# A selective-scan and mixture-of-experts layer: the pairwise add goes from VectorE to TensorE, and two TensorE evacuations move ahead of exponentials

**Profiler page.** How to read it: one execution, slowest core, us unless ns; L and a number is a source line. 1 busy time by engine, 2 the same in 40 slices (tenths; PEclk the granted TensorE clock), 3 DMA queues, 4 the chain that set the end, 5 groups by cost and what they waited for, 6 DMA issues and landing times.

```text
span 4608.2 us, 68657 instructions; the slowest of 8 cores (4544.6 to 4608.2 us)
## 1 busy us (share of the span) xinstructions
PE 2585.3 (56%) x17024; PEld 1890.9 (41%) x17024; DVE 2393.5 (52%) x3045; ACT 2026.0 (44%) x4233; POOL 262.1 (6%) x386
## 2 busy tenths in 40 slices
PE   2104756564665656566565656556565665756565
PEld 1103534353443434344453435344443543535343
DVE  0205374554747455474745547474544746455483
ACT  1204362544536353453625345363534536353452
POOL 0100010101001010100101010010101001010100
PEclk9557877787777878787677867777776677677766
DMA  7795333333433334343433434343333433343342
GB/s 113 109 111 142 124 124 116 127 117 113 140 104 124 126 118 131 103 144 95 128 120 120 126 106 145 97 133 118 124 118 104 134 110 124 115 128 117 113 129 82
DMA packets 329916, 549.66 MB, mean 119 GB/s; under 512 B 20457, under 2 KB 170090, under 8 KB 324530
## 3 DMA queue, kind: packets, MB, share of 16 engines
q1 hardware_dynamic: 319554, 473.49, 32.9%
q0 software_dynamic: 9968, 71.77, 8.2%
HBM read 557.31 MB, written 46.47 MB: 131 GB/s over the span
## 4 chain that ended last, share of the span: by engine, by line
PE 34%; ACT 21%; DMA 17%; issue 13%; DVE 7%; another core or an unknown queue 5%; POOL 2%; DVEq 0%; SPq 0%; ACTq 0%; POOLq 0%
PE P L259 32%; ACT dA L817 8%; DMA sb_in<-blob_in 5%; DMA sb_w<-blob_w 4%; DMA sb_out<-blob_out 3%; ACT scrb L939 3%; ACT L939 2%; DMA x_f<-x_t 2%; DMA sb_cd<-blob_cd 2%; POOL delta L697 1%; ACT xzh L580 1%; PE P L526 1%; DVE h_b L846 1%; DMA bc_dram<-bcB 1%
## 5 line engine op out<-in xcount | busy, mean ns | idle before, releaser
L817 ACT ACTIVATE dA<-delta,A_neg 128x256 f32<-128x256 f32 x2048 | 858.3, 496 | 718.9 <-DVE fixt L829 682.1
L846 DVE TENSOR_TENSOR_SCAN h_b<-dA,carry,dBx 128x1024 bf16<-128x1024 f32 x480 | 1128.3, 2351 | 84.0 <-DVE dA L842 83.7
L259 PE MATMUL P<-xn_b,sb_w 128*128 128x256 bf16 x4096 | 670.9, 336 | 704.1 <-ACT scrb L939 568.9
L259 PEld LDWEIGHTS P<-xn_b,sb_w 128*128 128x128 bf16 x4096 | 472.7, 118 | 897.4 <-issue 763.4
L259 PE MATMUL P<-scrb,sb_w 128*128 128x256 bf16 x4096 | 505.8, 285 | 55.1 <-DMA sb_w<-blob_w 48.0
L259 PEld LDWEIGHTS P<-scrb,sb_w 128*128 128x128 bf16 x4096 | 412.1, 102 | 134.5 <-issue 72.6
L810 DVE TENSOR_TENSOR dBx<-u_b,Bb 128x4096 bf16<-128x4096 bf16 x128 | 296.3, 2315 | 227.4 <-DMA Bb<-bc_dram 225.0
L259 PE MATMUL P<-xzh,sb_cd 128*128 128x256 bf16 x1024 | 209.4, 384 | 323.1 <-ACT xzh L580 157.7
L939 ACT ACTIVATE scrb<-P,b1c 128x256 bf16<-128x256 f32 x512 | 242.7, 474 | 311.1 <-PE P L259 274.3
L259 PE MATMUL P<-xn_b,sb_in 128*128 128x256 bf16 (+1 forms) x2176 | 297.5, 297 | 143.9 <-DMA sb_in<-blob_in 73.5
L949 DVE TENSOR_TENSOR scrb<-scrb,ge_all 128x1024 bf16<-128x1024 bf16 x128 | 88.4, 690 | 537.0 <-PE P L259 273.2
(11 more groups left out here) (116 smaller groups left out, 2689.8 us busy)
## 6 DMA issues: line engine op xcount, KB each, us to landing
sb_w<-blob_w SPq DMA_DIRECT2D x512, 512.0 KB, 4.3
sb_in<-blob_in SPq DMA_DIRECT2D x256, 256.0 KB, 3.1
sb_out<-blob_out SPq DMA_DIRECT2D x128, 512.0 KB, 4.7
sb_cd<-blob_cd SPq DMA_DIRECT2D x128, 256.0 KB, 3.4
Bb<-bc_dram POOLq DMA_DIRECT2D x16, 1024.0 KB, 4.8
Cb<-bc_dram POOLq DMA_DIRECT2D x16, 1024.0 KB, 6.9
blob_w<-w_w POOLq DMA_DIRECT2D x2, 8192.0 KB, 122.1
out<-stage SPq DMA_DIRECT2D x32, 512.0 KB, 3.2
```

The costliest lines, as they stand in the source:

```text
L259: return eng.matmul(out_ap, lhsT, rhs, start=first, stop=last, skip_group_check=True)
L817: return eng.activation(sb["dA"][:, slot * 256:(slot + 1) * 256], sb["delta"][:, g * 256:(g + 1) * 256], AF.Exp, scale=sb["A_neg"][:, g * ...
L846: return eng.tensor_tensor_scan(sb["h_b"][:, q0 * 256:(q0 + 4) * 256], apv(sb["dA"], s0 * 256, [[1, 1024]]), apv(sb["dBx"], dko + q0 * 256 ...
```

**Starting point.**

| what | value |
|---|---|
| median of the runs shown | 4581.56 us |
| the profiled execution's own time | 4609.7 us |
| its span on the slowest core (core 1) | 4608.2 us |
| spans of the other cores | 4544.6 to 4592.2 us |
| granted TensorE clock, core 1 | 0.737 of full speed |
| busy: PE, DVE, ACT, POOL | 56%, 52%, 44%, 6% of the span |

**Task.**

```python
xn = _layernorm(x, axis=-1)
s = _L0_attn_ref(xn, ...)              # the scan branch
g = _silu(_L0_ffn_ref(xn, ...))        # 8 experts, two of them chosen per token, and a shared one
x = x + s * g
# in the scan branch
xz = jnp.einsum('bld,ed->ble', hidden_states, in_proj_w)     # 2048 columns: x half and z half
x = jax.nn.silu(_dwconv_same(x, conv_x_w))
z = jax.nn.silu(_dwconv_same(z, conv_z_w))
def step(h, inp):
    x_t, d_t, B_t, C_t = inp
    dA = jnp.exp(d_t[:, :, None] * A)
    h = dA * h + (d_t * x_t)[:, :, None] * B_t[:, None, :]
    y = jnp.einsum('bdn,bn->bd', h, C_t)                      # a sum over the 16 states
    return (h, y)
y = jnp.concatenate([y, z], axis=1)                           # then the output projection
```

**Patch.** It has two parts. The pairwise add `hp` is taken out, and `idents_phase` reads all 16 states in every group instead of 8 partial sums in the groups 0 to 5. In the main loop, `in_proj_phase(i, 1)` goes ahead of `scan_group(i, 0)`, and `conv_phase(i, 1)` ahead of `scan_group(i, 1)`.

```diff
@@ scan_group
             S.add("dve", fhc, reads=("h", "Cb", dk), writes=(dk,), tag="hc%d.%d" % (i, g))
-            if g < GSPLIT:
-                def fps(eng, dko=dko):
-                    ev = apv(sb["dBx"], dko, [[512, 8], [1, 256]])
-                    od = apv(sb["dBx"], dko + 256, [[512, 8], [1, 256]])
-                    return eng.tensor_tensor(ev, ev, od, ALU.add)
-                S.add("dve", fps, reads=(dk,), writes=(dk,), tag="hp%d.%d" % (i, g))
@@ idents_phase
-            for n in range(0, DSTATE, 1 if g >= GSPLIT else 2):
+            for n in range(DSTATE):
@@ main loop
                 dt_phase(i)
                 gate_bcast(i)
+                in_proj_phase(i, 1)
                 scan_group(i, 0)
-                in_proj_phase(i, 1)
+                conv_phase(i, 1)
                 scan_group(i, 1)
-                conv_phase(i, 1)
```

**After the run.** Faster: a run takes 0.81% less time than it did.

The changed kernel takes 4536.76 us (median of 14 runs, 4528.39 to 4583.68) where the kernel before takes 4577.87 us (median of 12 runs beside it); the medians lie 41 us apart. The ratio is that of the means of the fast runs, those in which no die ran clearly longer at a lower clock than the other. It is 0.9919, with a 95% interval of 0.9897 to 0.994: 37 us or 0.8% faster, which is clear of zero and under the 2% that counts as a change here. The forecast was 4544 us, a ratio of 0.992.

A forecast was written before the change was run, and what follows sets the result against it. It took DVE to bound a chunk's first half and PE the second. 15 chunks x -2.4 us and -2 us in chunk 0 make -38 us: 4581.6 - 38 = 4544 us, 8-in-10 range 4505 to 4592 us.

The forecast's parts named there:

- What bounds: DVE's six scans bound a chunk's first half, 112.69 us; PE bounds the second, 153.19 us, and its order stays.
- The copies ahead of group 0: At a chunk's first scan, the z half's copies delay group 0's exponentials by 5.1 us, between 3.4 and 6.8.
- Group 0 to 1: From `hc` to the next `dbx`, 17 waits run under `hc`: 2.2 us instead of 3.96, gain 1.76 us.
- Groups 1 to 3: Two steps from `hc` to `dbx`: 2.8 us instead of 4.13, gain 1.33 each; a 0.31 us wait for ACT goes.
- Groups 3 to 5: Two steps from `hc` to `dbx`, 33 waits now under `hc`: 3.5 us instead of 5.35, gain 1.8 us each.
- The tail: After the last scan, eight further identity matmuls on PE's path add 0.87 us; the gate product gives back 0.1 us.
- Chunk 0: First chunk: the delay costs nothing because early scans end before the experts' weights arrive; counted as -2 us.
- The sum: Whole kernel: 15 chunks x -2.4 = -36 us, with the first chunk's -2 together -38 us, giving 4544 us.
- the waits would not hide under `hc`: Rival: in the scans, DVE does not win back the delay; 4659 us, or 4684 with the longer delay; chance 0.11.
- PE would give it back: Rival: denser PE work lowers the clock, the second half takes 2.7 us more per chunk; 4584 us, chance 0.14.
- A warmer PE: Rival: shorter idle spans end the slow start of `ffn_expert` after the scans, -2 us a chunk; 4514 us, chance 0.10.
- the switches of tables eat the slack: Rival: each ACT table switch costs 1.4 us more, so group 1 starts 1.2 us late; 4562 us, chance 0.05.

The follow-up runs named there:

- The order alone: The kernel before with only the new order of the main loop, the pairwise add kept: 4666.77 us, ratio 1.016 to the kernel before.
- the third run: The changed kernel with `conv_phase(i, 1)` put back behind group 1's scan: 4572.66 us, ratio 0.9969 to the kernel before.
- the last run: The kernel before without the add, one wait per semaphore on DVE, z half's projection inside group 0's scan, its convolution before group 1's: 4456.03 us, ratio 0.9709.

**Why the prediction was right, point by point.**

**What bounds.** Right. The first half of a chunk followed DVE: it got shorter by what DVE's chain lost, less the delay of its start. Taken over the chunks 1 to 15 it went from 112.9 us (cores 4 to 7 of the profile before) to 110.8 us (the mean of all cores after), -2.1 us where -2.4 was forecast. The second half, over the chunks 1 to 14, was 153.7 us before on those cores and 153.0 after: it kept its length within what cores differ among themselves (152.9 to 154.1 on the four before).

**The copies ahead of group 0.** Right in its mechanism: 5.1 us were forecast; from the end of `dt_phase` to the first exponential, the mean over 15 chunks is 4.7 to 6.0 us on the eight cores, 5.5 us on the mean of all, within the bounds of 3.4 to 6.8. Before, they started 0.1 us ahead of that end, so the delay is 5.6 us. The order alone shows what it costs: +1.6%.

**Group 0 to 1.** 2.2 us as forecast. The gain is 1.44 us on the mean of the chunks 1 to 14 (group 0's first exponential to group 1's `dbx`: 17.31 to 15.87 us), not 1.76: the ninth chunk's 3.96 us held a pause of 0.36 us among the waits that many other chunks don't have.

**Groups 1 to 3.** 2.8 us as forecast, and the wait of group 2's scan on ACT is gone.

**Groups 3 to 5.** 3.5 us as forecast (3.46; 3.81 where the waits paused once for 0.36 us; 3.60 on the mean, where the mean before was 5.48). The waits run under `hc`, which the trace of before could not show.

**The tail.** Eight more matmuls take 0.88 us, as forecast, but the step from the first matmul of that `ffn_expert` to `ffn_w2` grew by only 0.45 us on the mean of all cores (7.53 to 7.98, chunks 1 to 14). In part that is because in many chunks the gate product had held `ffn_w2` longer than in the ninth: from the `dd_b` matmul to `ffn_w2` it took 0.30 us on the mean of core 5 and 0.34 on core 1, where the ninth chunk shows 0.21, and it takes 0.11 after. The forecast +0.77 was too large.

**Chunk 0.** The forecast's -2 was too small. From group 2's `dbx` to the same `ffn_w2` it went from 71.5 to 72.2 us before to 65.9 to 67.5 us: -5.5 us on the mean of the cores.

**The sum.** 15 x -2.1 - 5.5 = -37 us; the ratio says -37 too, with an interval of 27 to 47, and -38 was forecast. The terms that were too kind (delay +0.5, group 0 to 1 +0.3 a chunk) and those that were too harsh (groups 3 to 5 -0.2 and tail -0.3 a chunk, chunk 0 -3.5 once) cancelled. The mechanism held, but that the forecast is closer than its terms is luck. The inner bounds of the forecast were added wrongly: 15 x 1.7 us on either side of 4544 us is 4518 to 4570 us, not 4526 to 4572.

**The rivals.** That the waits would not hide under `hc` is refuted by the 17 and 33 waits counted above. That PE would give it back is refuted by the second half. A warmer PE did not come, though the idle span ahead of that `ffn_expert` fell from 8.49 us (the row below is from before) to 5.67 us: its 30 matmuls took 5.31 us, not 3.65. That the switches of tables eat the slack did not come: group 1's first fix-up at 2467.86 follows its `dbx` without idle time, and the four exponentials that it needs were done 1.4 us earlier (2464.74 + 1.7).

```profile
2586.74 0.58 PE L259 MATMUL P<-xn_b,sb_w 128*128 128x256 bf16 x2 [8.49 <-ACT scrb L939]
```

By the Trainium skill ("ScalarE: Activation LUTs", "Table sets: the hidden batching unit") activations should be batched by set, so exponentials should not be split by a SiLU, whose table is another. The runs say the opposite for this place: the split costs 16 more loads, none on the path, and the kernel without the split (the third run) is 0.5% slower. The Trainium skill's price of a switch, load plus a drain of 1.38 us ("ScalarE: Activation LUTs", "What ACT_TABLE_LOAD costs"), is not seen either: the SiLU starts 1.29 us after the start of its load, and the load back to the exponentials starts 0.03 us after the SiLU's end.

**What to carry to other kernels.**

A change of several edits should be priced edit by edit along the chain that bounds its stage: here one edit by itself was worth -2.1% and the other cost 1.6%, and each could be read from one chunk of the trace. An evacuation that waits for another engine should not be put ahead of work that the bounding engine needs at once. Idle time ahead of an instruction with many waits may be the waits themselves: count the wait instructions, and keep only the highest value per semaphore, where, as here, semaphores only count up.

**What the hardware showed that I had not expected.**

A wait instruction on DVE takes 0.069 us even when its value has long been reached, and the waits of an instruction run while the one ahead of it still executes. Keeping one wait per semaphore took 8897 wait instructions on DVE down to 2564 and gave 1.5% in the changed kernel by the ratios, 0.9% by the chunks of its trace; on SP and the other engines it gave nothing that could be measured. And a table load waits together with the activation that needs it, 4.33 us in the last run, so it was not hidden in that wait: behind each of the 16712 table loads in the traces of all nine kernels, over all cores, the next activation starts 1.29 to 1.30 us after its load.
